# A graph layer on one core: folding tables of sums by accumulating transfers, and another order of the prologue

## The chip, the cores and the metric

The kernel runs on one core of a Trainium2 chip. The time is that of one execution on the device, in microseconds (us). Six units matter: TensorE (PE; its weight loads are listed as PEld), VectorE (DVE), ScalarE (ACT), GpSimd (POOL or Pool), SyncE (SP, which here issues plain transfers) and the 16 DMA engines.

## The reference, cut to what matters

A layer of a graph network over 6250 nodes with 64 features and 200000 edges:

```python
h = maximum(layernorm(x), 0)
msg = maximum(concat([h[dst], edge_attr]) @ W1a + b1a, 0) @ W1b + b1b
summed = segment_sum(msg, src, 6250)          # per node
counts = segment_sum(1, src, 6250)
agg = summed / maximum(counts, 1)
out = x + maximum(concat([h, agg]) @ W2a + b2a, 0) @ W2b + b2b
```

The edges are sorted by `dst`, and `src` is random. W1b is applied after the sum (it is linear), so the kernel sums the rows of the inner `maximum` and an edge count: 65 numbers per node.

## The kernel before, in words

**Layout.** Node n lies in partition n // 50, column n % 50 (`NT` = 50 columns); 13 turns of 4 columns (`NTURNS`, `NPG`) walk over them. `xs` holds x, `xc` a second array of that shape, `dense` the sums of the dense edges, 65 words per column.

**Prologue.** SP loads dst_row (the node ids of the edges' targets by group, 115 partitions), the first 16 columns of x, the weights, the bias rows, src_row (115 partitions), src_col (128 partitions), then the other 34 columns of x (lines 432 to 441). Pool makes constants, clears `dense` (L595), casts src_row (L599), writes `dense` four times into the tables of sums in DRAM (L593), and copies the iota (L604). ScalarE casts dst_row (L777). DVE makes the turn tables (L940 to L944), the smallest target of each group (L951, the minima), which SP sends through DRAM to have them on all partitions, and later the largest (L958, the maxima).

Then a software pipeline runs over the 13 turns; `pipelined` gives each engine a list of stages with their leads, and each engine works it off in that order, so it is the order of the work. DVE: norm, rstd, square_sum, centre, row_sum and p_keep (leads 2 to 6, p_keep 0; L994, L989, L985, L979, L975, L1000). ScalarE: h_keep, square, root, high, mid (L796, L785, L790, L800, L804). TensorE: transposes (L1461) and p_rows (L1468), that is h @ W1a's upper half into PSUM. Pool: rest (L615) and low (L619). `p_keep` adds the bias row b1a to p while it moves it from PSUM to `xc`; high, rest, mid and low cut p into three bf16 parts, which SP stores as the table of p in three pieces. ScalarE turns src_col into floats (L809) in turn 5.

After the turns DVE computes the lane and the bucket of each dense edge's source (L1014 to L1019, five operations on 920 columns), ten masks (L1023), and with TensorE the ranks of the edges within their buckets (L1038), from which a flag says that the fast path fits. All engines then wait for the flag.

**Main loop.** 115 groups of 1024 dense edges and 108 of 768 sparse ones. TensorE computes z (L1513, L1519), routes the dense edges' rows by one-hot matmuls (L1549) and sums them into nodes (L1563); DVE adds these to `dense` (L1139, each time one bucket of 5 columns; the ten buckets are finished in order during the last five cycles). Pool scatters the sparse groups' rows with add into four tables of sums in DRAM (L626), the last 12 tiles into tables 0 and 1 only (`LATE`, `KEPT`).

**Epilogue.** Table 3 is loaded into `xc` while the loop still runs (L533), table 2 into the work area (L535). After the last sum DVE adds table 3 onto `dense` (L1147), SP loads tables 0 and 1 in five chunks (L544), Pool adds tables 1 and 2 onto table 0 (L766, L768), DVE adds `dense` (L1407). Then the second pipeline over 13 turns: counts, inverse, mean (L1411, L1416, L1422), transposes (L1689), hidden layer (L1695, L1697), a base with the biases for nodes that have edges (L906, L1704, L912), sum and maximum (L1429, L900), second layer (L1711), result (L1433), and the store in three parts.

The order of its DVE stages is set by one line of the kernel before, and the loads of the tables by another:

```python
pipelined([(3, add_dense), (3, counts), (3, inverse), (1, hidden_sum), (3, mean_of), (0, result)])
sp.wait_ge(summed, done(PER * DENSE))   # then load_sums per chunk, tables 0 and 1
```

Of the kernel before, what the change touches and what calls it, by code (L numbers as in the profile page):

```python
# [6 lines left out]
P = 128  # L7
# [46 lines left out]
CONSTS = 18  # L54
POWER_STEP = 1 << 23
# [93 lines left out]
def gnn_kernel(nc, x, e_t, e_rows, src_col, dst_col, src_row, dst_row, weights, row_biases, out):  # L149
# [5 lines left out]
    with ExitStack() as ctx:  # L155
# [52 lines left out]
        assert (TABLES - 1) * NTP * W <= AREA  # L208
# [7 lines left out]
        free = MACRO * BUCKETS * RW // 2 if MACROS % 2 else 0  # L216
        tab = [words(a, NTP * W) for a in ((0 if free else NTP * W), free + (1 if free else 2) * NTP * W, free)]
        assert NTP * W <= BUCKETS * MACRO * RW // 2
        early_tab = xc[:].rearrange("p t d -> p (t d)")[:, 0:NT * W]
        total = tab[0].rearrange("p (t w) -> p t w", w=W)  # L220
# [15 lines left out]
        iota_f = words(at + 2 * DT + DT // 2, DT)  # L236
        key = words(0, DT)
        earlier_b = sb("earlier_b", [P, TURNS, P], bf16)
        turn_i = stage[:, 0:TURNS].bitcast(i32)
        turn = stage[:, TURNS:2 * TURNS]  # L240
        wrap = stage[:, 2 * TURNS:3 * TURNS]
        order_i = stage[:, 16:16 + 2 * P].bitcast(i32)
        order = stage[:, 16 + 2 * P:16 + 3 * P].bitcast(i16)
# [98 lines left out]
        def halves(kind, g):  # L342
# [5 lines left out]
        sums_in = [sem(f"sums_in{c}") for c in range(len(CHUNKS))]  # L348
# [24 lines left out]
        high_ready, rest_ready, mid_ready, low_ready = sems("high_ready rest_ready mid_ready low_ready")  # L373
# [7 lines left out]
        table_done, early_in, half_in, early_added = sems("table_done early_in half_in early_added")  # L381
        gidx_ready = sems("gidx_ready_s gidx_ready_d")
        dsum_ready, dpick_ready, dsidx_ready, dense_ended, sums_done = sems(
            "dsum_ready dpick_ready dsidx_ready dense_ended sums_done")

        tables_in, pool_part, pool_sum, added, xb_ready, pads_ready = sems("tables_in pool_part pool_sum added xb_ready pads_ready")
# [31 lines left out]

        def pipelined(stages):


            for t in range(-max(lead for lead, _ in stages), NTURNS):
                for lead, stage in stages:
                    if 0 <= t + lead < NTURNS:
                        stage((t + lead) % 2, t + lead)

        with nc.Block() as block:

            @block.sync
            def _(sp):  # L430
                x_rows = x.rearrange("(p t) d -> p t d", t=NT)
                sp.dma_start(row_i[0], dst_row).then_inc(rows_in[0], 16)
                for k, (m, n) in enumerate(X_PARTS):
                    a, b = cols(m, n)
                    sp.dma_start(xs[:, a:b, :], x_rows[:, a:b, :]).then_inc(x_in[k], 16)
                    if k == 0:
# [3 lines left out]
                        sp.dma_start(row_i[1], src_row).then_inc(rows_in[1], 16)  # L440
                        sp.dma_start(ids_i, src_col).then_inc(src_in, 16)
# [95 lines left out]
                sp.wait_ge(sums_done, 1)  # L537
                sp.wait_ge(summed, done(PER * DENSE))
                sp.wait_ge(slots_ready, done(DENSE))

                def load_sums(c, m, n):
                    a, b = (k * W for k in cols(m, n))
                    for t in range(KEPT):
                        sp.dma_start(tab[t][:, a:b],  # L544
                                     sums[t][0:REAL, :].rearrange("(p t) w -> p (t w)", t=NT)[:, a:b]
                                     ).then_inc(sums_in[c], 16)
# [1214 lines left out]
```

## Time and profile before

| | us |
|---|---|
| median of three runs | 1448.33 (1445.06 to 1450.76) |
| the profiled execution | 1445.55 |
| its span (first to last instruction) | 1443.7 |
| busy: PE, DVE, POOL, ACT | 1347.3, 1340.7, 1107.6, 858.9 |
| mean granted TensorE clock | 0.980 |

The profile is of one execution; times in it count from the span's start. A timeline row gives start, duration, engine, line and operation, output and inputs; "x4" stands for four instructions merged into the row, with the time from the first's start to the last's end, and the bracket at the end for the idle time before it and what ended that. The granted clock is a share of full speed: 1.00 is 2.4 GHz, 0.50 is 1.2 GHz.

### The profile page before, as it was taken

The page shows a single profiled execution, that of the slowest core. Times are in us where ns is not written, and L with a number is a line of the kernel's source. Part 1 is how long each engine was busy: PE and PEld are TensorE (multiplying, and loading weights), DVE is VectorE, ACT ScalarE, POOL GpSimd, SP SyncE. Part 2 cuts the span into 40 slices and gives each one's busy share as a digit, 9 for nine tenths or more (in the row PEclk, how much of TensorE's full clock was granted, in tenths as well). Part 3 has the DMA queues.
Part 4 walks back from the last instruction along what each step waited for, and adds up shares of the span by engine and source line. Part 5 has one row for each costly group of instructions (what it writes and reads, how often), then busy time and mean ns, then how long its engine had stood idle before and what let it go on. Part 6 is the DMA issues. An engine that isn't in the chain of part 4 may idle for free. (4 is left out here: it accounts for less than half of the span.)

```text
span 1443.7 us, 66451 instructions
## 1 busy us (share of the span) xinstructions
PE 1347.3 (93%) x27502; PEld 1295.7 (90%) x27502; DVE 1340.7 (93%) x4194; ACT 858.9 (59%) x1853; POOL 1107.6 (77%) x737
## 2 busy tenths in 40 slices
PE   1667899999999999999999999999999999999967
PEld 1456899999999999999999999999999999999965
DVE  6889899999999899999999999999999999999877
ACT  2427566666666666666666566656666666666605
POOL 3527888887888878887788868888688887888744
PEclk9589999999999999999999999999999999999989
DMA  7737566776677657776677757776677776767352
GB/s 223 269 70 148 101 117 118 126 124 116 118 127 127 112 113 128 123 133 101 125 126 125 125 103 128 122 128 118 114 131 118 120 127 118 117 122 121 48 146 74
DMA packets 224935, 178.59 MB, mean 124 GB/s; under 512 B 149616, under 2 KB 191726, under 8 KB 223479
## 3 DMA queue, kind: packets, MB, share of 16 engines
q1 hardware_dynamic: 130324, 145.66, 38.2%
q0 software_dynamic: 94304, 28.63, 27.8%
q8 instruction: 218, 3.57, 1.0%
q14 instruction: 89, 0.73, 0.2%
HBM read 140.88 MB, written 33.31 MB: 121 GB/s over the span
## 5 line engine op out<-in xcount | busy, mean ns | idle before, releaser
L626 POOL DMA_INDIRECT sums<-vv,sidx x648 | 1045.3, 1613 | 275.2 <-issue 180.5
L854 ACT ACTIVATE area<-rank_ps 64x392 bf16<-64x392 f32 x1150 | 563.9, 490 | 140.7 <-PE rank_ps L1549 115.3
L1563 PE MATMUL rank_ps<-area 128*128 128x65 bf16 x17250 | 625.6, 193 | 7.1 <-issue 4.1
L1563 PEld LDWEIGHTS rank_ps<-area 128*128 128x128 bf16 x17250 | 597.4, 98 | 23.8 <-issue 10.7
L1549 PE MATMUL rank_ps<-r_d,oh 128*128 128x196 bf16 x4600 | 495.8, 249 | 16.2 <-DVE oh L1117 7.3
L1549 PEld LDWEIGHTS rank_ps<-r_d,oh 128*128 128x128 bf16 x4600 | 380.1, 96 | 29.4 <-issue 8.3
L1132 DVE TENSOR_SCALAR area<-iota,local 128x640 bf16<-128x640 int16 x1150 | 393.2, 406 | 4.1
L1117 DVE TENSOR_SCALAR oh<-iota,rank 128x640 bf16<-128x640 int16 x920 | 310.9, 407 | 7.2 <-PE rank_ps L1549 5.7
L831 ACT ACTIVATE r_d<-z_ps 128x512 f32<-128x512 f32 x247 | 147.6, 597 | 78.4 <-PE z_ps L1519 73.4
L842 ACT ACTIVATE vv<-c_ps 128x396 f32<-128x396 f32 x108 | 54.1, 501 | 226.9 <-PE c_ps L1538 225.2
L1139 DVE TENSOR_TENSOR dense<-rank_ps,dense 128x325 f32<-128x325 f32 x230 | 112.1, 487 | 45.5 <-PE rank_ps L1563 44.9
L1513 PE MATMUL z_ps<-wts,et_d 128*128 128x128 f32 x920 | 132.3, 287 | 0.0
L1085 DVE TENSOR_TENSOR r_s<-r_s 128x384 f32<-128x384 f32 x216 | 119.9, 555 | 3.7
L1074 DVE TENSOR_SCALAR same<-ids_s,srcf 128x128 bf16<-128x128 int16 x648 | 118.6, 278 | 0.0
L1513 PEld LDWEIGHTS z_ps<-wts,et_d 128*128 128x128 f32 x920 | 113.4, 194 | 0.0
L1513 PE MATMUL z_ps<-wts,et_s 128*128 128x128 f32 x648 | 100.3, 291 | 1.2 <-issue 1.0
L1513 PEld LDWEIGHTS z_ps<-wts,et_s 128*128 128x128 f32 x648 | 82.5, 194 | 2.0 <-issue 1.6
L1538 PE MATMUL c_ps<-r_s,same 128*128 128x64 bf16 (+1 forms) x1944 | 81.2, 193 | 2.7 <-issue 1.4
L831 ACT ACTIVATE r_s<-z_ps 128x384 f32<-128x384 f32 x108 | 52.8, 489 | 44.8 <-PE z_ps L1519 43.8
L1538 PEld LDWEIGHTS c_ps<-r_s,same 128*128 128x128 bf16 x1944 | 68.3, 97 | 5.0 <-issue 3.8
L1096 DVE TENSOR_TENSOR r_d<-r_d 128x512 f32<-128x512 f32 x98 | 67.2, 685 | 1.7
L1067 DVE TENSOR_SCALAR hots_s<-ids_s,basew 128x384 bf16<-128x384 int16 x216 | 65.1, 342 | 0.9 <-issue 0.8
(193 smaller groups left out, 769.5 us busy)
## 6 DMA issues: line engine op xcount, KB each, us to landing
ids_s<-ids SPq DMA_DIRECT2D x216, 192.0 KB
et_d<-in_e_t SPq DMA_DIRECT2D x115, 256.0 KB
ids_d<-ids SPq DMA_DIRECT2D x115, 256.0 KB
et_s<-in_e_t SPq DMA_DIRECT2D x108, 192.0 KB
sums<-vv,sidx POOLq DMA_INDIRECT x648
sums<-dense POOLq DMA_DIRECT2D x4, 1657.5 KB
wp_s<-p_table SPq DMA_DIRECT2D x216, 15.8 KB
wp_d<-p_table SPq DMA_DIRECT2D x115, 15.8 KB
```

Of the source, the lines that this page charges most:

```text
L626: nc.gpsimd.indirect_dma_start(out=sums[t][:, :], out_offset=bass.IndirectOffsetOnAxis(ap=index, axis=0), in_=rows, in_offset=None, comput ...
L831: nc.scalar.activation(rows3(kind, g)[:, :, PARTS[r]:PARTS[r] + D], z, ACT.Relu).then_inc(split_ready[kind], 1)
L854: ins = nc.scalar.activation(routed[on, t.div(MACRO).mod(2), first:second + 1:second - first, t.mod(MACRO), :], bank[on, :, :], ACT.Copy)
L1074: ins = nc.vector.tensor_scalar(same[:, g.mod(2), k, :], ids_s[:, g.mod(SR), 0, k * P:(k + 1) * P], srcf[:, column_of(S, g, k):column_of(S ...
L1085: nc.vector.tensor_tensor(r3[S][:, :, PARTS[r + 1]:PARTS[r + 1] + D], r3[S][:, :, at:at + D], halves(S, g)[:, :, at:at + D], ALU.subtract) ...
L1117: ins = nc.vector.tensor_scalar(oh1[:, k, :], iota[:], pos[:, bass.ds(t.value(k * DENSE), 1)], None, ALU.is_equal)
L1132: nc.vector.tensor_scalar(oh2[:, g, :], iota[:], local[:, n.mod(2), g:g + 1], None, ALU.is_equal).then_inc(nodes_ready, 1)
L1139: nc.vector.tensor_tensor(part, l2_ps[h][:, 0:BW], part, ALU.add).then_inc(summed, 1)
L1513: nc.tensor.matmul(z_ps[kind][:, j * P:(j + 1) * P], et[kind][:, slot, j * P:(j + 1) * P], wts[:, C_W1A_BOT:C_W1A_BOT + P], start=j == 0, ...
L1538: t = nc.tensor.matmul(c_ps[b][:, k * R:k * R + n], same[:, b, k, :], halves(S, g)[:, k, PARTS[r]:PARTS[r] + n], start=r == 0, stop=r == 2)
L1549: ins = nc.tensor.matmul(l1_ps[f % 2][:, i * RW:(i + 1) * RW], oh1[:, k, block * P:(block + 1) * P], halves(DN, t)[:, k, :], start=k == si ...
L1563: ins = nc.tensor.matmul(l2_ps[h][:, u * W:u * W + w], oh2[:, g, u * P:(u + 1) * P], rows[:, PARTS[r]:PARTS[r] + w], start=g % MACRO == 0 ...
```

## The change

In the epilogue the four tables are no longer loaded and added by engines. Pool issues transfers that read a slice of a table in DRAM and add it onto `dense` in place (`accum_op`), in three slices of 10, 20 and 20 columns (`FOLDS`). Each waits for the one before it on its slice (`folded[c]`), the first one for the sums of the slice's buckets. Tables 2 and 3 are folded onto slices 0 and 1 as soon as Pool has issued its last scatter, tables 0 and 1 after their scatters have landed, and then all four onto slice 2. The early loads, Pool's adds, `add_early` and `add_dense` go; `counts` makes maximum and reciprocal once per slice.

In the prologue x is loaded first, in three parts, then weights, bias rows, the rest of x, src_col, dst_row, src_row. The clearing of `dense` and the iota copy move to ScalarE. Lanes and buckets move from DVE to Pool (six operations, ahead of src_row's cast and of the writes of the tables). The turn tables, the minima and the maxima on DVE move into the pipeline, at row_sum of turns 11, 7 and 9; the cast of dst_row moves into ScalarE's. The bias row is added by a matmul of ones with a row that is zero in all partitions but one; `high` reads PSUM, `p_keep` subtracts high from PSUM, and Pool's `rest` goes. The leads of DVE's stages grow by one.

```diff
-X_PARTS = [(0, 4), (4, NTURNS)]
+X_PARTS = [(0, 2), (2, 6), (6, NTURNS)]
-CHUNKS = [(0, 1), (1, 3), (3, 6), (6, 9), (9, NTURNS)]
+FOLDS = [(0, 10), (10, 30), (30, NT)]
...
+        def folds_of(m):
+            return 1 + next(c for c, (_, last) in enumerate(FOLDS) if min((m + 1) * NPG, NT) <= last)
...
             def _(sp):
-                sp.dma_start(row_i[0], dst_row).then_inc(rows_in[0], 16)
                 for k, (m, n) in enumerate(X_PARTS):
                     a, b = cols(m, n)
                     sp.dma_start(xs[:, a:b, :], x_rows[:, a:b, :]).then_inc(x_in[k], 16)
-                    if k == 0:
+                    if k == 1:
                         sp.dma_start(wts[:], weights).then_inc(w_in, 16)
                         sp.dma_start(rowb[:].rearrange("p b d -> p (b d)"), row_biases.to_broadcast([P, 2 * D])
                                      ).then_inc(rowb_in, 16)
-                        sp.dma_start(row_i[1], src_row).then_inc(rows_in[1], 16)
-                        sp.dma_start(ids_i, src_col).then_inc(src_in, 16)
+                sp.dma_start(ids_i, src_col).then_inc(src_in, 16)
+                sp.dma_start(row_i[0], dst_row).then_inc(rows_in[0], 16)
+                sp.dma_start(row_i[1], src_row).then_inc(rows_in[1], 16)
...
-                sp.wait_ge(table_done, 1)
-                sp.dma_start(early_tab, sums[TABLES - 1][0:REAL, :].rearrange("(p t) w -> p (t w)", t=NT)).then_inc(early_in, 16)
-                sp.wait_ge(summing, done(BUCKETS * (DENSE - MACRO)))
-                sp.dma_start(tab[2][:, 0:NT * W], sums[2][0:REAL, :].rearrange("(p t) w -> p (t w)", t=NT)).then_inc(half_in, 16)
...
+                def fold(t, c, nth):
+                    first, last = FOLDS[c]
+                    part = slice(first * W, last * W)
+                    if nth:
+                        pool.wait_ge(folded[c], 16 * nth)
+                    else:
+                        pool.wait_ge(summed, done(PER * DENSE - (NT - last) // UNITS))
+                    pool.dma_start(dense[:, part], sums[t][0:REAL, :].rearrange("(p t) w -> p (t w)", t=NT)[:, part],
+                                   accum_op=ALU.add).then_inc(folded[c], 16)
...
                     cycles(cycle)
+                    early = range(KEPT, TABLES)
+                    for t in early:
+                        pool.wait_ge(scattered[t], 16 + 16 * len(range(t, OPEN, TABLES)))
+                    for nth, t in enumerate(early):
+                        fold(t, 0, nth)
+                        fold(t, 1, nth)
                     for k in range(KEPT):
                         t, before = table_of(SPARSE * TILES[S] + SPILL - 1 - k)
                         pool.wait_ge(scattered[t], 32 + 16 * before)
+                    for t in range(KEPT):
+                        fold(t, 0, TABLES - KEPT + t)
+                        fold(t, 1, TABLES - KEPT + t)
+                    for nth in range(TABLES):
+                        fold(nth, 2, nth)
...
-                pipelined([(3, h_keep), (7, square), (6, root), (1, high), (0, mid), (0, indices)])
+                pipelined([(3, h_keep), (7, square), (6, root), (1, high), (0, mid), (7, indices)])
...
                 def row_sum(b, m):
-                    if m == 1:
+                    if m == 2:
+                        bias_row()
+                    if m == 7:
+                        narrowest()
+                    if m == 9:
                         widest()
+                    if m == 11:
+                        turns()
...
                 def p_keep(b, m):
-                    dve.wait_ge(p_raw, done(m + 1))
+                    dve.wait_ge(high_ready, done(m + 1))
                     nc.vector.tensor_tensor(xc[:, bass.ds(m * NPG, NPG), :],
                                             z_ps[b][:, 0:NPG * D].rearrange("p (t d) -> p t d", d=D),
-                                            rowb[:, 0:1, :].to_broadcast([P, NPG, D]), ALU.add).then_inc(p_ready, 1)
+                                            parts[:, bass.ds(m * NPG, NPG), 0, :], ALU.subtract).then_inc(p_ready, 1)
...
-                pipelined([(2, norm), (3, rstd), (4, square_sum), (5, centre), (6, row_sum), (0, p_keep)])
+                pipelined([(3, norm), (4, rstd), (5, square_sum), (6, centre), (7, row_sum), (0, p_keep)])
...
                 def counts(b, m):
+                    for c, (first, last) in enumerate(FOLDS):
+                        if folds_of(m) > c >= (folds_of(m - 1) if m else 0):
+                            last = NTP if last == NT else last
+                            dve.wait_ge(folded[c], 16 * TABLES)
+                            nc.vector.tensor_scalar(stat[:, 1, first:last], total[:, first:last, D], 1.0, None,
+                                                    ALU.max).then_inc(counts_ready, 1)
+                            dve.wait_ge(counts_ready, c + 1)
+                            nc.vector.reciprocal(stat[:, 2, first:last], stat[:, 1, first:last]).then_inc(inverse_ready, 1)
...
-                pipelined([(3, add_dense), (3, counts), (3, inverse), (1, hidden_sum), (3, mean_of), (0, result)])
+                pipelined([(3, counts), (1, hidden_sum), (3, mean_of), (0, result)])
...
-                        t = nc.tensor.matmul(z_ps[b][:, j * P:(j + 1) * P], ht[:, bass.ds(m * HALF + j * P, P)],
-                                             wts[:, C_W1A_TOP:C_W1A_TOP + P], start=True, stop=True)
+                        nc.tensor.matmul(z_ps[b][:, j * P:(j + 1) * P], ht[:, bass.ds(m * HALF + j * P, P)],
+                                         wts[:, C_W1A_TOP:C_W1A_TOP + P], start=True, stop=False)
+                        t = nc.tensor.matmul(z_ps[b][:, j * P:(j + 1) * P], ones[:], bias_once, start=False, stop=True)
                     t.then_inc(p_raw, 1)
```

The operations on Pool that take the place of DVE's L1014 to L1019 are the same expressions, with the one that multiplies and adds cut in two.

## Rows read from the trace of the kernel before

**Rows 1.** The page: busy tenths of TensorE in 40 equal slices.

```profile
PE   1667899999999999999999999999999999999967
```

**Rows 2.** Busy by stretch (us, each engine's busy time, granted clock, DMA share, GB/s).

```profile
4.00:14.00 10.00, 0.00 (x0) 0.00 (x0) 4.72 (x12) 0.20 (x1) 4.73 (x8) 1.00 1.01 246
14.00:26.00 12.00, 0.66 (x2) 0.29 (x2) 10.46 (x23) 5.48 (x11) 2.91 (x3) 1.00 0.34 140
...
30.00:34.00 4.00, 3.11 (x13) 2.74 (x14) 3.99 (x16) 1.75 (x6) 0.00 (x0) 1.00 1.00 416
...
38.00:48.00 10.00, 8.35 (x30) 5.93 (x30) 10.00 (x31) 7.68 (x25) 7.54 (x12) 0.50 0.92 374
...
50.00:54.00 4.00, 4.00 (x20) 4.00 (x20) 1.81 (x5) 3.30 (x10) 4.00 (x7) 0.50 0.74 279
...
69.00:80.00 11.00, 9.26 (x124) 6.84 (x121) 10.18 (x9) 0.00 (x0) 0.00 (x0) 1.00 0.23 67
```

**Rows 3.** DMA issues of the start: size each, us from issue to landing.

```profile
area<-in_dst_row SPq DMA_DIRECT2D x1, 805.0 KB
...
srcf<-in_src_col SPq DMA_DIRECT2D x1, 784.0 KB, 21.9
...
wts<-in_weights SPq DMA_DIRECT2D x1, 385.0 KB, 14.3
```

**Rows 4.** Timeline of the start: DVE's chain, one ScalarE step, Pool's copy.

```profile
13.80 2.21 DVE L951 TENSOR_REDUCE glow<-area 115x1 f32<-115x1024 int32 x2 [3.79 <-DMA area<-in_dst_row]
...
27.16 0.96 POOL L604 CAST area<-area 128x920 f32<-128x920 int32 x1
29.69 0.42 DVE L975 TENSOR_REDUCE stat<-xs 128x4 f32<-128x256 f32 x1 [4.64 <-DMA xs<-in_x]
...
42.86 0.41 DVE L994 TENSOR_TENSOR stage<-xc,stat 128x256 f32<-128x256 f32 x1
...
43.58 0.67 DVE L979 SCALAR_TENSOR_TENSOR xc<-stat,xs 128x256 f32<-128x256 f32 x1
...
44.80 0.40 ACT L800 ACTIVATE area<-xc 128x256 bf16<-128x256 f32 x1
44.84 0.41 DVE L994 TENSOR_TENSOR stage<-xc,stat 128x256 f32<-128x256 f32 x1
...
54.22 0.98 DVE L1014 TENSOR_SCALAR oh<-srcf 128x920 f32<-128x920 f32 x1
...
60.51 4.00 DVE L1023 TENSOR_SCALAR area<-area 128x920 bf16<-128x920 bf16 x10
...
84.84 1.62 PE L1513 MATMUL z_ps<-wts,et_s 128*128 128x128 f32 x6 [0.56 <-issue]
```

**Rows 5.** Timeline of the loop's end: early load, TensorE's idle time, last scatter, last add.

```profile
1367.90 0.33 SPq L533 DMA_DIRECT2D xc<-sums  x1
...
1376.06 9.11 PE L1563 MATMUL rank_ps<-area 128*128 128x64 bf16 x272 [1.49 <-issue]
...
1389.70 1.63 POOL L626 DMA_INDIRECT sums<-vv,sidx  x1 [0.30 <-issue]
...
1397.52 0.50 DVE L1139 TENSOR_TENSOR dense<-rank_ps,dense 128x325 f32<-128x325 f32 x1 [1.78 <-PE rank_ps L1563]
```

**Rows 6.** Timeline of the epilogue: the means of turns 2 and 7.

```profile
1411.63 0.52 DVE L1422 TENSOR_TENSOR stage<-area,stat 128x256 f32<-128x256 f32 x1
...
1424.21 0.41 DVE L1422 TENSOR_TENSOR stage<-area,stat 128x256 f32<-128x256 f32 x1
```

**Rows 7.** Transfers: Pool's table writes, their first bytes, a small load, scatters 1380 to 1395.

```profile
24.72 2.45 POOL L593 DMA_DIRECT2D sums<-dense  x4
...
26.00:26.25 0.25, 0.00 (x0) 0.00 (x0) 0.00 (x0) 0.00 (x0) 0.25 (x2) 1.00 1.63 570
...
area<-sums SPq DMA_DIRECT2D x2, 130.0 KB, 2.6
...
q0 software_dynamic: 864, 0.20, 23.1%
```

More of the change, by code:

```diff
@@ L213, in words @@
             return area[0:parts, first:first + n]
[L216 to L220, printed above, removed]
+        total = dense[:].rearrange("p (t w) -> p t w", w=W)
         n_routed, n_oh2 = MACRO * BUCKETS * RW, BUCKETS * LOCAL // 2
@@ L347, in gnn_kernel @@
         x_in = [sem(f"x_in{k}") for k in range(len(X_PARTS))]
-        sums_in = [sem(f"sums_in{c}") for c in range(len(CHUNKS))]
+        folded = [sem(f"folded{c}") for c in range(len(FOLDS))]
         rows_in = [sem(f"rows_in{r}") for r in range(2)]
@@ L610, in of_turn @@
                     return parts[:, bass.ds(m * NPG, NPG), c, :]
-                def rest(b, m):
-                    pool.wait_ge(high_ready, done(m + 1))
-                    turn = xc[:, bass.ds(m * NPG, NPG), :]
-                    nc.gpsimd.tensor_tensor(turn, turn, of_turn(m, 0), ALU.subtract).then_inc(rest_ready, 1)
                 def low(b, m):
@@ L619, in low @@
                     nc.gpsimd.tensor_tensor(of_turn(m, 2), xc[:, bass.ds(m * NPG, NPG), :], of_turn(m, 1), ALU.subtract).then_inc(low_ready, 1)
[L621 removed]
+                pipelined([(0, low)])
                 pool.wait_ge(consts_ready, CONSTS)
@@ L755, in _ @@
                     pool.wait_ge(dsrc_in, 16 * DENSE)
-                    pool.sem_inc(table_done, 1)
-                pool.sem_inc(sums_done, 1)
-                pool.sem_inc(pool_part, START)
-                pool.sem_inc(pool_sum, START)
-                pool.wait_ge(pads_ready, TABLES - 1)
-                pool.wait_ge(half_in, 16)
-                for m in range(NTURNS):
-                    part = bass.ds(m * (NPG * W), NPG * W)
-                    pool.wait_ge(tables_in, done(m + 1))
-                    nc.gpsimd.tensor_tensor(tab[0][:, part], tab[0][:, part], tab[1][:, part], ALU.add).then_inc(pool_part, 1)
-                    pool.wait_ge(pool_part, done(m + 1))
-                    nc.gpsimd.tensor_tensor(tab[0][:, part], tab[0][:, part], tab[2][:, part], ALU.add).then_inc(pool_sum, 1)
+                    for t in range(TABLES):
+                        fold(t, 0, t)
+                        fold(t, 1, t)
+                    for t in range(TABLES):
+                        fold(t, 2, t)
             @block.scalar
@@ L961, in widest, with turns @@
                     nc.vector.tensor_reduce(wides[:], wide[:], AX.X, ALU.add).then_inc(wides_ready, 1)
+                def turns():
+                    dve.wait_ge(consts_ready, CONSTS)
+                    power = power_i[:].bitcast(f32).rearrange("p (a b) -> p a b", a=1).to_broadcast([P, TILES[S], 1])
+                    dve.wait_ge(ones_ready, 7)
+                    nc.vector.tensor_copy(r3[S][:, :, W:R], power).then_inc(ones_ready, 1)
+                    step(nc.vector.tensor_scalar(wrap, turn, P - 0.5, -float(P), ALU.is_gt, ALU.mult))
+                    step(nc.vector.tensor_tensor(turn, turn, wrap, ALU.add))
+                    for r in range(TURNS):
+                        nc.vector.tensor_scalar(earlier_b[:, r, :], order[:, r * TURN_P:r * TURN_P + P], turn[:, r:r + 1], None,
+                                                ALU.is_gt).then_inc(turns_ready, 1)
                 def of(m, k):
@@ L1139, in add_sums @@
                     nc.vector.tensor_tensor(part, l2_ps[h][:, 0:BW], part, ALU.add).then_inc(summed, 1)
-                def add_early(k):
-                    if k == 0:
-                        dve.wait_ge(early_in, 16)
-                    part = slice(k * PER * BW, (k + 1) * PER * BW)
-                    dve.wait_ge(summed, done(PER * (DENSE - MACRO + k + 1)))
-                    nc.vector.tensor_tensor(dense[:, part], dense[:, part], early_tab[:, part], ALU.add).then_inc(early_added, 1)
                 def add_bias():
@@ L1291, in fast @@
                     cycles(cycle)
-                    for m in range(MACRO):
-                        add_early(m)
                 def general():
@@ L1391, in general @@
                     cycles(cycle)
-                    for m in range(MACRO):
-                        add_early(m)
                 fit = dve.value_load(fits_i[0:1, 0:1], min_val=0, max_val=1)
```

140 lines of the change are left out of this document (57 added, 83 removed).

## The prediction, made before the changed kernel was run

> **What bounds the kernel now.** I read the page first. TensorE is busy 9 tenths or more in all but the first five and the last two of 40 slices (1, 6, 6, 7, 8 and 6, 7) [rows 1]; slices 3 to 5 are the loop before its sums set in. The main loop is not touched by the change, so the question is what the two ends of the span are worth: 84.8 us before the first z matmul of the loop [rows 4] and 45.7 us after S, the last add of dense sums (1397.52 + 0.50 = 1398.0, to the end of the span at 1443.7) [rows 5].
>
> Next, busy time by stretch for the start [rows 2], with the sizes of its loads [rows 3]. From 4 to 14 us all DMA engines are busy and 246 GB/s come in; from 14 to 26 us only a third are, at 140 GB/s, since what is left then is the row ids on 115 partitions. DVE's first real work waits until 13.80 for dst_row, and it stops again until 29.69 for the second part of x, which is last in the queue [rows 4]. From there DVE is the pace: one turn (norm, reciprocal, square sum, centre, row sum, p_keep) takes 1.97 us (L994 at 42.86, next at 44.84), then lanes and buckets L1014 to L1019 (54.22 to 60.51), masks L1023, ranks, flag, and the loop at 84.84 [rows 4]. All of this is one chain on DVE: what is taken off it before 60.51 moves the loop forward, until another load is late.
>
> Third, the timeline of the end. After S come five adds of an early table, loads of two tables, a Pool add of three tables, a DVE add, and then 13 turns at about 2.3 to 2.5 us: the mean of turn 2 is at 1411.63, that of turn 7 at 1424.21 [rows 6].
>
> All sums are made against the profiled execution: 1445.55 us, span 1443.7 with 1.85 around it. The median of the runs is 1448.33 (1445.06 to 1450.76), 2.8 above, so the difference is carried over to the median. About 0.5% (7.2 us) is what a measurement of this kernel can tell from no change.
>
> **Prologue.** (1) Ahead of dst_row there now stand x 1600 KB, weights 385, bias rows 64 and src_col 784, 2.90 MB: at 246 GB/s from about 3 us that is 14.8; dst_row, 0.82 MB at 140 GB/s, adds 5.9; with about 0.7 to land, 21.4. src_row follows at about 27.3 [rows 2, 3]. x itself is in by about 10. So DVE does the first seven row sums early and then stops at the new place of the minima (row_sum of turn 7) until 21.4. Behind that wait stand all thirteen p_keep and all masks. The zeroing of dense, now on ScalarE, and the iota copy there (about 4 us, before the first square) are hidden by this same wait; without it they would cost those 4.
>
> (2) From 21.4: minima and two small ops 2.4 (L951), row sum and p_keep 0.7: 24.5 for turn 0. In the new order p_keep waits for ScalarE's high, which stands behind square and root of the centre that DVE has just made. By the rows: norm to centre 0.72, centre 0.41 where Pool does not hold it up, from the end of centre (44.25) to the end of L800 (45.20) 0.95, p_keep 0.33: 2.4 a turn instead of 1.97 [rows 4]. Six turns: 14.4. The maxima (2.75, as the minima and three small ops) and the turn tables (about 1.45) now stand inside turns 2 and 4, and hide 0.6 each of that wait: 3.0 net. That is 41.9. The last six turns have no row sums: before, 20 matmuls in 4.00 us at six a turn, 1.2 to 1.3 each [rows 2]: 49.7.
>
> (3) The bias now goes through TensorE: four more passes a turn, 10 instead of 6. With the granted clock at 0.50 a pass took 0.20 (50 to 54 us) to 0.28 (38 to 48 us) [rows 2], so 2.0 to 2.8 a turn, beside a DVE turn of 2.4; in the last six turns it is on the path, 6 x 4 x 0.20 = 4.8 if the clock stays at 1.2 GHz, next to nothing at 2.4 GHz. I take a quarter, 1.2, because at the same busy share as from 38 to 48 us (0.84) the stretch from 69 to 80 was granted 1.00 [rows 2]. p_keep ends at 50.9.
>
> (4) Lanes and buckets (6.3 us) leave DVE. On Pool they are five passes like L604 (0.96) and one with two inputs, some 7 us from about 17 to 25 [rows 4]; needed at 50.9, so free with 25 us of cover. Then masks start at 50.9 instead of 60.51: **-9.6**, and the rest of the chain to the loop (24.3 us) is unchanged. Late next could be: the zero writes (issued at about 30, 6.6 MB, done by about 46), the bases (asked for at 24 instead of 16, but their queue is then nearly empty), the last table store and the id and window loads on SP, which follow Pool's low and so come some 9 us earlier too. Each has about 10 us in hand; if src_row were that late, the mask step would wait for its cast.
> Bounds: dst_row 2 us earlier and no TensorE cost, -12.8; dst_row 2 us later and TensorE pacing eleven turns at 2.8 from 24.5, -3.
>
> **End of the main loop.** The loads of two whole tables at 1367.90 and 1371.70 go. Beside them TensorE stood idle 1.5 us for nothing visible, just before 1376.06, and Pool's scatters ran late, the last at 1389.70 [rows 5]. The first may come back, or return with the new transfers: 0 to -1.6, taken at **-0.8**. The second lets Pool finish at about S - 10 instead of S - 6.7.
>
> **Epilogue.** Three slices of the nodes (10, 20 and 20 of 50 columns), four tables each, each transfer waiting for the one before it on its slice. The nodes of slices 0 and 1 are summed by about S - 9.5, so folding starts at about S - 9. Slice 1 takes four folds f in a row; the first fold of slice 2 lands about 1.1 after them, and three more follow: slice 2 is complete at S - 9 + 7f + 1.1. Turn 7 needs it; counts and the wait before mean 0.9, and from the mean of turn 7 to the end was 1443.7 - 1424.21 = 19.5 [rows 6], which the cheaper DVE turn does not shorten, because a turn goes round through TensorE and ScalarE. So the end stands at S - 9 + 7f + 1.1 + 20.4, against S + 45.7: a difference of **7f - 33.2**. Everything hangs on f, an accumulating load of 666 KB, which the trace does not have. From below: a Pool transfer moves its first bytes 1.3 after its issue (24.72 to 26.0), and a load of 130 KB lands 2.6 after issue with 0.3 for its bytes [rows 7], so about 2.0 is fixed; 666 KB at 416 GB/s [rows 2] is 1.6: f = 3.6, and 7f - 33.2 = -8. From above: the scatter-adds moved 0.20 MB in 23.1% of 15 us on 16 engines, 3.6 GB/s per engine [rows 7]; at that f = 13.6, +62. They are runs of 260 B, though, and a fold has runs of 5200 B, like the loads of the tables; so I stay near the lower end, but with the bytes counted twice, as dense must be fetched as well as the table: 2.0 + 3.2 = 5.2, **+3.2**.
> The Trainium skill (Collectives: The Full Stack, The bandwidth ceiling: the fold count and why AG ≠ RS ≠ AR) says of adding transfers that they need two source reads on one ring and run at about half a copy's rate. By that rule the sum stays as it is; by the plain loads' row alone it would be 11 us lower; no run here shows such a transfer with long runs.
>
> **Sum:** -9.6 - 0.8 + 3.2 = -7.2: 1438.4 for a profiled execution like this one, **1441** for the median.
>
> **Rivals.** (A) The add costs no bandwidth, f = 3.6: -9.6 - 0.8 - 8.0 = -18.4, 1430. For it: the loads of long runs in the trace are near full rate; against it: the second fetch. (B) Slower: seven folds in series become the bound of the end. From f = 7.3 (666 KB in 5.3 us, 126 GB/s) the loss is over 0.5%; at f = 8 it is +22.8 - 10.4 = +12.4, 1461. For it: the scatter-adds, the only adds in the trace, are far slower per byte than loads; against it: their runs are short. (C) TensorE at 1.2 GHz paces the prologue, which then gives 4.2: -4.2 - 0.8 + 3.2, 1446.5. For it: clock 0.50 from 38 to 54 us at busy shares of 0.84 and 1.00 [rows 2]; against it: the full clock of 69 to 80 us, and that more passes make the engine busier. (D) x first does nothing, since DVE stops for dst_row anyway: that is in the sum already; what is left if dst_row lands no earlier than 26 is -5, 1445.7.
>
> **How the numbers follow.** Forecast 0.40, and it lies on the line between faster and same: half each. A 0.22, all faster. B 0.18, all slower. C and D 0.20: same 0.16, faster 0.04. So faster 0.46, same 0.36, slower 0.18. The range reaches from A with a little more prologue, 1428, to B's f = 7.6, 1458; beyond that I leave some 0.15.
>
> **What would show it.** In the changed profile: the minima at about 21; masks at 51 and the first loop matmul at 75; a centre to p_keep gap of about 1; granted clock and matmul time in the 30s and 40s (C); no idle TensorE near the end of the loop; folds spaced by f on Pool's queue, and DVE standing still before the counts of turn 7. If masks start after 57 the prologue part is wrong; if the folds are under 4.2 or over 6.5 apart, the epilogue part is.

## The result: the start came forward, the folds took back twice that

The changed kernel is slower: 1454.12 us (1450.25 to 1456.47, 10 runs) against 1446.75 (1443.57 to 1450.76, 10 runs), a ratio of 1.005 with an interval of 1.0036 to 1.0063, so some 7 us lost where 7 were forecast to be won. The two profiled executions show the same: a span of 1450.4 us after, 1443.7 before, +6.7.

The timeline of the changed kernel's start (VectorE, TensorE, then Pool; columns as in [rows 4]):

```profile
19.91 2.21 DVE L945 TENSOR_REDUCE glow<-area 115x1 f32<-115x1024 int32 x2 [3.57 <-DMA area<-in_dst_row]
...
25.54 2.26 DVE L1006 TENSOR_TENSOR stage<-xc,stat 128x256 f32<-128x256 f32 x1
...
32.83 1.12 DVE L1006 TENSOR_TENSOR stage<-xc,stat 128x256 f32<-128x256 f32 x1
...
52.95 1.17 DVE L1032 TENSOR_SCALAR area<-area 128x920 bf16<-128x920 bf16 x2
...
77.46 0.77 PE L1504 MATMUL z_ps<-wts,et_s 128*128 128x128 f32 x2 [0.56 <-issue]
```

```profile
16.97 1.84 POOL L580 TENSOR_SCALAR oh<-srcf 128x920 f32<-128x920 f32 x1 [10.81 <-ACT srcf L807]
18.90 3.32 POOL L582 TENSOR_SCALAR oh<-oh 128x920 f32<-128x920 f32 x1
...
24.93 2.58 POOL L586 TENSOR_TENSOR oh<-oh,srcf 128x920 f32<-128x920 f32 x1
...
28.70 3.34 POOL L590 TENSOR_SCALAR area<-area 128x920 bf16<-128x920 f32 x1
31.99 1.67 POOL L593 CAST ids_s<-area 115x1792 int16<-115x1792 int32 x1
```

The masks start at 52.95 instead of 60.51 and the loop's first matmul at 77.46 instead of 84.84 [rows 4]: 7.4 us. What does not look like the forecast is Pool: its lanes last from 16.97 to 32.04, and while they run one of VectorE's norms (L1006) takes 2.26 us instead of the 0.41 of L994 in [rows 4]; the norm at 32.83, beside the cast of src_row that follows the lanes on Pool, takes 1.12.

The timeline of its end (VectorE's last sum and the places where it stands still, then Pool's last scatter and folds):

```profile
1386.71 0.50 DVE L1148 TENSOR_TENSOR dense<-rank_ps,dense 128x325 f32<-128x325 f32 x1 [2.76 <-PE rank_ps L1554]
1400.86 0.17 DVE L1406 TENSOR_SCALAR stat<-dense 128x10 f32<-128x10 f32 x1 [13.65 <-DMA dense<-sums]
1405.62 0.18 DVE L1406 TENSOR_SCALAR stat<-dense 128x20 f32<-128x20 f32 x1 [3.54 <-DMA dense<-sums]
1428.88 0.18 DVE L1406 TENSOR_SCALAR stat<-dense 128x22 f32<-128x22 f32 x1 [11.15 <-DMA dense<-sums]
```

```profile
1374.12 1.56 POOL L613 DMA_INDIRECT sums<-vv,sidx  x1 [0.78 <-DMA sums<-vv,sidx]
...
1377.39 0.97 POOL L667 DMA_DIRECT2D dense<-sums  x1 [0.72 <-DVE dense L1148]
...
1399.40 1.75 POOL L667 DMA_DIRECT2D dense<-sums  x2 [4.44 <-DMA dense<-sums]
1409.27 0.87 POOL L667 DMA_DIRECT2D dense<-sums  x1 [8.12 <-DMA dense<-sums]
1415.97 0.85 POOL L667 DMA_DIRECT2D dense<-sums  x1 [5.83 <-DMA dense<-sums]
1422.53 0.86 POOL L667 DMA_DIRECT2D dense<-sums  x1 [5.71 <-DMA dense<-sums]
```

S, the end of the last dense add, is at 1387.2 here, 10.8 earlier than the 1398.0 of [rows 5]. The end of the span is S + 63.2 instead of S + 45.7: +17.5. The counts are made once per slice, so their three rows are the moments at which the slices were complete, and VectorE stood 13.65, 3.54 and 11.15 us for them. Busy time by stretch says what the rest did meanwhile (columns as in [rows 2]):

```profile
1390.00:1400.00 10.00, 0.00 (x0) 0.00 (x0) 0.00 (x0) 0.00 (x0) 2.28 (x4) 0.50 0.90 158
1400.00:1410.00 10.00, 7.37 (x25) 5.75 (x26) 2.69 (x9) 3.50 (x9) 1.88 (x3) 0.50 0.75 134
1410.00:1420.00 10.00, 8.77 (x52) 6.43 (x51) 4.04 (x12) 6.25 (x16) 0.99 (x2) 1.00 0.68 106
1420.00:1430.00 10.00, 0.00 (x0) 0.00 (x0) 1.09 (x5) 0.30 (x1) 0.86 (x1) 0.69 0.55 97
```

In the first and the last of these rows, for nearly 20 us, only the DMA engines worked (and Pool issued). So the balance of the two profiles is -7.4 for the start, -3.4 within the loop (S moved by 10.8, the loop's first matmul by 7.4), +17.5 for the end: +6.7.

### The profile page after: what moved, and what is told of

It reads as the page before. It is cut to its first block and busy times, and to the rows that moved or that the text cites. A ratio compares the mean times of both kernels' runs of the same rounds, so it can differ in the third digit from the quotient of the medians.

```text
span 1450.4 us, 66461 instructions
## 1 busy us (share of the span) xinstructions
PE 1359.1 (94%) x27554; PEld 1306.7 (90%) x27554; DVE 1319.4 (91%) x4150; ACT 860.5 (59%) x1854; POOL 1099.2 (76%) x714
## 5 line engine op out<-in xcount | busy, mean ns | idle before, releaser
L1554 PEld LDWEIGHTS rank_ps<-area 128*128 128x128 bf16 x17250 | 597.1, 98 | 20.3 <-issue 6.4
L1529 PEld LDWEIGHTS c_ps<-r_s,same 128*128 128x128 bf16 x1944 | 68.6, 97 | 5.1 <-issue 4.6
```

The lines of the kernel that those rows point to most:

```text
L1529: t = nc.tensor.matmul(c_ps[b][:, k * R:k * R + n], same[:, b, k, :], halves(S, g)[:, k, PARTS[r]:PARTS[r] + n], start=r == 0, stop=r == 2)
L1554: ins = nc.tensor.matmul(l2_ps[h][:, u * W:u * W + w], oh2[:, g, u * P:(u + 1) * P], rows[:, PARTS[r]:PARTS[r] + w], start=g % MACRO == 0 ...
```

## The experiments

Thirteen profiled executions are compared below by four numbers from their timelines: the loop's first matmul, from there to the 211th of the 230 dense adds, from that add to S, and from S to the end. The early loads and the folds begin only after the 211th add. A ratio is against runs of the kernel before on the same chip. The chips differ: the median of the kernel before is 1446.75 in the runs of the result, 1441.40 on the chip of x1 to x4, 1440.01 on that of x5 to x9, 1444.56 on that of x10 and x11, and 1445.66 on that of x12, so the second column is best compared within a chip.

| | first matmul | to add 211 | add 211 to S | S to end |
|---|---|---|---|---|
| before | 84.84 | 1242.3 | 70.9 | 45.7 |
| after | 77.46 | 1239.1 | 70.7 | 63.2 |
| x1 new prologue only | 76.99 | 1238.5 | 73.0 | 45.9 |
| x2 folds only | 84.63 | 1233.0 | 69.5 | 63.6 |
| x3 plain loads as folds | 77.95 | 1236.9 | 69.2 | 45.6 |
| x4 lanes on VectorE | 77.41 | 1232.6 | 71.5 | 58.8 |
| x5 four slices | 76.14 | 1235.5 | 71.8 | 52.0 |
| x6 old order of loads | 90.89 | 1238.1 | 71.2 | 45.9 |
| x8 paced early loads | 77.17 | 1237.4 | 68.6 | 51.6 |
| x9 and minima later | 77.23 | 1237.9 | 69.4 | 49.1 |
| x10 lanes in gaps | 74.64 | 1238.9 | 69.0 | 46.1 |
| x11 before, again | 84.01 | 1239.9 | 71.0 | 45.7 |
| x12 folds onto a table | 73.09 | 1243.0 | 72.7 | 48.2 |

**The two halves apart.** x1 is the changed kernel with the epilogue of the kernel before, x2 the kernel before with the new epilogue (x2 is the reverse of this diff, on the other prologue):

```diff
-FOLDS = [(0, 10), (10, 30), (30, NT)]
+CHUNKS = [(0, 1), (1, 3), (3, 6), (6, 9), (9, NTURNS)]
-                        fold(t, 0, nth)
...
+                sp.dma_start(early_tab, sums[TABLES - 1][0:REAL, :]...).then_inc(early_in, 16)
...
-                pipelined([(3, counts), (1, hidden_sum), (3, mean_of), (0, result)])
+                pipelined([(3, add_dense), (3, counts), (3, inverse), (1, hidden_sum), (3, mean_of), (0, result)])
```

> The prologue of the changed kernel with the epilogue of the kernel before. Theory (the prologue gives 7.4 us, the folds take back 17.5): masks start at about 53, the first loop matmul at about 77.5, S (the last add of dense sums) between 1387 and 1391, and the end at S + 45.7, so a span of 1433 to 1436 and a time of about 1439 (ratio 0.994 to 0.996). Rival (the loop or the old loads swallow the earlier start, since they are paced by something else): S stays at 1395 to 1398 and the time within 2 us of the kernel before.

> The folds alone, with the prologue of the kernel before. Theory: first loop matmul at 84.8 as before, S at 1395 to 1398, slice 2 complete about S + 41.7 and the end about S + 63, so a span of 1458 to 1461 and a ratio of 1.010 to 1.012. Rival (the folds are late only because the changed prologue shifted Pool's work against the loop): the end at S + 50 or less, ratio below 1.004.

x1: 1436.22 us, ratio 0.9966 (0.9953 to 0.9979), by the ratio 4.9 us faster. x2: 1453.74, ratio 1.0097 (1.0077 to 1.0118), 14.0 slower, with slice 2 complete at S + 41.6. The two ratios together make 1.0063, at the upper end of the interval of the whole change, so within their intervals the halves add up, and the folds are late without the new prologue too. x1's theory held for the start (76.99) and S (1388.49), not quite for the ratio; the gain is smaller than the 7.4 us of the start. x2's theory held for the start and the folds, but S came at 1387.1 and not between 1395 and 1398: its main loop was shorter, which is taken up below.

**What the add costs.** x3 leaves out `accum_op` only:

```diff
-                    pool.dma_start(dense[:, part], ..., accum_op=ALU.add).then_inc(folded[c], 16)
+                    pool.dma_start(dense[:, part], ...).then_inc(folded[c], 16)
```

> The changed kernel with the folds as plain loads onto the same place, issued by Pool in the same order with the same waits; it leaves out all the additions of tables (the last table stands in place of the sums). Theory (the price is in the add, which fetches the destination as well): a plain transfer of 650 KB lands 3.6 to 4.2 us after its issue instead of 6.4, slice 2 is complete by about S + 25 and the end comes at about S + 46, a span of 1432 to 1436. Rival (the price is in issuing from Pool and waiting twelve times in a row, whatever is moved): landings of 5.5 us and more, the end at S + 58 or later.

Pool's issues of slice 2 in x3, a chain of plain loads (the first row also holds the last load of slice 1):

```profile
1389.57 1.06 POOL L667 DMA_DIRECT2D dense<-sums  x2 [2.60 <-DMA dense<-sums]
1395.99 0.53 POOL L667 DMA_DIRECT2D dense<-sums  x1 [5.37 <-DMA dense<-sums]
1400.61 0.53 POOL L667 DMA_DIRECT2D dense<-sums  x1 [4.09 <-DMA dense<-sums]
1405.09 0.53 POOL L667 DMA_DIRECT2D dense<-sums  x1 [3.95 <-DMA dense<-sums]
```

Alone on its queue a plain load of 650 KB follows the last one by 4.62 and 4.48, a fold by 6.70 and 6.56. That is more than the 3.6 to 4.2 of the theory, but far from the 5.5 of its rival. The queue's line in the DMA view (packets, MB, share of 16 engines) says why, first for the changed kernel from 1390 to 1430, then for x3 from 1389 to 1410:

```profile
q0 software_dynamic: 1214, 4.90, 71.5%
```

```profile
q0 software_dynamic: 749, 3.41, 50.1%
```

4.90 MB in 71.5% of 16 engines' 40 us is 10.7 GB/s per busy engine; 3.41 MB in 50.1% of 21 us is 20.3. The folds moved at 0.53 of the plain loads' rate. x3 ends at S + 45.6, no better than the 45.7 of the old epilogue: in this run, with the add free, folding only drew level.

**Fixed time or bytes.** x5 cuts the last slice:

```diff
-FOLDS = [(0, 10), (10, 30), (30, NT)]
+FOLDS = [(0, 10), (10, 30), (30, 40), (40, NT)]
                     for nth in range(TABLES):
                         fold(nth, 2, nth)
+                        fold(nth, 3, nth)
```

> The changed kernel with the last slice cut in two (30 to 40 and 40 to 50), the two chains of four folds issued in turn, so that one's fixed time lies beside the other's bytes. Theory (a fold of 650 KB is about 2 us fixed and 4.4 of bytes): a round of two half folds takes 4.4 to 5 instead of 6.5, the last fold lands 4 to 6 us earlier against S than in the changed kernel, and the end comes at S + 57 to S + 59. Rival (the transfers are bounded by bytes alone, there is no fixed time to hide): rounds of 6 to 6.6 and the end at S + 62 or later.

Pool's issues of slice 2 (every second one of the chain) and VectorE's counts of the last two slices in x5:

```profile
1399.36 0.85 POOL L667 DMA_DIRECT2D dense<-sums  x1 [5.50 <-DMA dense<-sums]
...
1404.31 0.85 POOL L667 DMA_DIRECT2D dense<-sums  x1 [2.48 <-DMA dense<-sums]
...
1409.30 0.85 POOL L667 DMA_DIRECT2D dense<-sums  x1 [1.64 <-DMA dense<-sums]
```

```profile
1414.06 0.17 DVE L1408 TENSOR_SCALAR stat<-dense 128x10 f32<-128x10 f32 x1 [4.38 <-DMA dense<-sums]
1421.10 0.16 DVE L1408 TENSOR_SCALAR stat<-dense 128x12 f32<-128x12 f32 x1
```

A round of 650 KB takes 5.0 instead of 6.6, as the theory said, and the last slice is waited for no more. The end, S + 52.0, is better than expected, mostly because this run's folds of slices 0 and 1 stood earlier against S: slice 1 was complete at S + 14.0, and at S + 18.4 in the changed kernel. In x4 (below) it was complete at S + 14.2 and the end came at S + 58.8, so the cut is worth some 6.8. The time, of one run, is 1438.11 beside 1440.01 for before.

**Lanes on Pool or on VectorE.** x4 takes Pool's six operations out and puts the five of the kernel before back behind VectorE's turns:

```diff
-                nc.gpsimd.tensor_scalar(by_tile(lane), source, 1.0 / NT, middle, ALU.mult, ALU.add).then_inc(lane_step, 1)
...
-                dve.wait_ge(lane_step, 6)
+                step(nc.vector.tensor_scalar(by_tile(lane), source, 1.0 / NT, middle, ALU.mult, ALU.add))
...
```

> The changed kernel with lanes and buckets on VectorE after the turns, as before, and not on Pool. Theory (Pool's fifteen us of lanes hold VectorE's turns up by about 5 us, so that the move netted only about 1): no norm or row sum of the turns over 0.6 us because of Pool's lanes, last p_keep at about 47.5 to 49, masks at 53.5 to 55.5, first loop matmul at 78 to 80. Rival (the move is worth the whole 6.3 us): last p_keep at 52.6 as in the changed kernel, masks at 59, first loop matmul at 83.5.

VectorE in x4: the norm beside the now quiet Pool, first lane operation, masks; then TensorE's start:

```profile
25.34 0.41 DVE L988 TENSOR_TENSOR stage<-xc,stat 128x256 f32<-128x256 f32 x1
...
48.88 0.98 DVE L1013 TENSOR_SCALAR oh<-srcf 128x920 f32<-128x920 f32 x1
...
54.47 3.17 DVE L1022 TENSOR_SCALAR area<-area 128x920 bf16<-128x920 bf16 x10
```

```profile
77.41 1.62 PE L1494 MATMUL z_ps<-wts,et_s 128*128 128x128 f32 x6 [0.56 <-issue]
```

The same norm takes 0.41, the turns end at 48.96 instead of 53.03, the lanes then cost 5.6 in line, and the loop starts 0.05 us earlier than in the changed kernel, and earlier than the theory's 78 to 80. The masks come 1.5 later and the loop does not: Pool has finished by then, and the ten masks take 3.17 instead of the 4.11 that they take beside its last operations (as in x6 and x10 below), and the ranks behind them take 0.6 less. Moving the lanes to Pool was worth nothing that can be told from the 76.1 to 78.0 at which the other kernels with this prologue start their loop. (The end of x4 is nearer to S because its folds were issued earlier against S; that is not part of this question.)

**The order of the loads.** x6 is x1 with the loads as before:

```diff
-X_PARTS = [(0, 2), (2, 6), (6, NTURNS)]
+X_PARTS = [(0, 4), (4, NTURNS)]
...
+                sp.dma_start(row_i[0], dst_row).then_inc(rows_in[0], 16)
...
```

> The changed prologue with the epilogue of the kernel before, but the loads in the old order: dst_row first, x in two parts, its 34 columns last. Theory (what moved the loop is that x is there early; all of the gain hangs on the order of the loads): VectorE waits at row sum of turn 4 until about 29.7, the last p_keep ends at 56 to 61, and the first loop matmul comes at 81 to 86, so all or most of the 7.4 us are gone. Rival (x first does nothing, the gain is the shorter chain of VectorE): first loop matmul at 77 to 79.

VectorE in the timeline of x6, the first row sum of the second part of x, and the masks:

```profile
26.50 0.42 DVE L1004 TENSOR_REDUCE stat<-xs 128x4 f32<-128x256 f32 x1 [6.67 <-DMA xs<-in_x]
...
66.11 4.11 DVE L1049 TENSOR_SCALAR area<-area 128x920 bf16<-128x920 bf16 x10
```

The second part of x is waited for until 26.50 and the masks start at 66.11, 13.6 later than in x1; the loop starts at 90.89, later than the theory's 81 to 86. The new pipeline with the old order is 6 us worse than the kernel before: without the new order of the loads nothing of the gain is left. What the new order would give the old pipeline no run shows.

**The early loads, and the minima.** x8 is x1 with the two table loads of [rows 5] in five pieces, each issued when the one before it had landed; x9 also has the minima at turn 9 and the maxima at 10:

```diff
-                sp.dma_start(early_tab, sums[TABLES - 1][0:REAL, :]...).then_inc(early_in, 16)
+                for c in range(PIECES):
...
+                    sp.dma_start(early_tab[:, a:b], sums[TABLES - 1][0:REAL, :]...[:, a:b]).then_inc(early_in, 16)
+                    sp.wait_ge(early_in, 16 * (c + 1))
...
-                    if m == 7:
+                    if m == 9:
                         narrowest()
```

> The changed prologue with the epilogue of the kernel before, the two early table loads cut into five pieces each, and each piece issued when the one before it has landed. Theory (the two whole tables at full DMA rate starve what TensorE waits for near the end of the loop: 2.6 us of idle TensorE and a lower clock behind it): no idle time of TensorE over 0.5 us between 1355 and the last sums, S 2.5 to 4 us earlier against the start of the loop than with whole tables, the end at S + 45.7, ratio 0.993 to 0.995. Rival (TensorE's idle time there has nothing to do with the loads): the same 2 to 3 us of idle time, ratio 0.9966 as with whole tables.

> As the run with paced loads, and the minima at row sum of turn 9 instead of 7 (the maxima at turn 10). Theory (VectorE's stop of 3.6 us for dst_row is on the path of everything up to the loop): no idle VectorE at the minima, the last p_keep and the masks 3 to 3.6 us earlier (masks at 49 to 50), first loop matmul at 73.5 to 74.5, ratio 0.990 to 0.993. Rival (another thing is as late: src_col's casts, Pool's lanes or the bases through DRAM): masks at 52 or later, or masks early and the first loop matmul still at 76.5 to 77.5.

Near the end of the loop x1, with whole tables, has TensorE's idle time of 1.88 for nothing visible (its timeline), and a lower granted clock around it (busy by stretch); x8 has neither. The other kernels with whole tables stood idle there, too (before 1.49, x6 0.49 and 1.61, x11 0.96), but at a granted clock of 1.00, so the lower clock is of x1 alone. The fences are x1's timeline, x1's stretches and x8's:

```profile
1368.14 19.81 PE L1591 MATMUL rank_ps<-area 128*128 128x64 bf16 x580 [1.88 <-issue]
```

```profile
1365.00:1370.00 5.00, 2.93 (x69) 2.74 (x66) 2.19 (x7) 0.00 (x0) 1.37 (x2) 0.84 0.38 76
1370.00:1375.00 5.00, 5.00 (x137) 4.94 (x135) 2.81 (x8) 0.00 (x0) 4.39 (x3) 0.82 0.24 17
```

```profile
1365.00:1370.00 5.00, 5.00 (x161) 4.81 (x157) 4.07 (x14) 0.00 (x0) 2.88 (x2) 1.00 0.52 90
1370.00:1375.00 5.00, 5.00 (x156) 4.79 (x155) 3.97 (x14) 0.00 (x0) 3.60 (x3) 1.00 0.63 130
```

x8's last stretch to S is 68.6, x1's 73.0, but the last pieces were so late that the tables after S came late too (first issued at S + 6.6, in x1 at S + 0.1; end at S + 51.6): ratio 0.9964 (0.9950 to 0.9978), nothing gained over x1. x9 reached 0.9948 (0.9934 to 0.9961), short of its theory. Its minima no longer wait, and yet its masks start at 52.49, x1's at 52.55, as the rival said. VectorE was busy instead, held up by Pool's lanes, here at one norm of x9:

```profile
25.70 2.39 DVE L1030 TENSOR_TENSOR stage<-xc,stat 128x256 f32<-128x256 f32 x1
```

**Pool quiet.** x10 takes the lanes off Pool and puts one operation ahead of p_keep in each of turns 5, 6, 7, 10 and 11; the minima stay at turn 9 as in x9, and the early loads have two pieces in flight:

```diff
+LANES_AT = (5, 6, 7, 10, 11)
...
                 def p_keep(b, m):
+                    if m in lanes:
+                        step(lanes[m]())
                     dve.wait_ge(high_ready, done(m + 1))
...
+                    if c > 1:
+                        sp.wait_ge(early_in[c % 2], 16 * (c // 2))
```

> The changed prologue without Pool's lanes: VectorE computes lanes and buckets, one operation ahead of p_keep in turns 5, 6, 7, 10 and 11, where it waits for ScalarE; minima at row sum of turn 9; the epilogue of the kernel before with the early loads in five pieces, two in flight. Theory (Pool's work beside VectorE holds VectorE up, which is why moving the lanes and moving the minima each gained nothing; with Pool quiet the stop for dst_row is really on the path): no norm over 1 us between 16 and 27, last p_keep at 46 to 48.5, masks at 46.5 to 49, first loop matmul at 69.5 to 72.5, the early loads done before S and the end at S + 45.7, ratio 0.987 to 0.991. Rival (the table writes, ScalarE or the loads for the loop are as late, whatever VectorE does): masks at 51 or later, or masks early and the first loop matmul at 76 or later; ratio 0.993 to 0.996.

VectorE's masks in the timeline of x10:

```profile
50.18 4.11 DVE L1056 TENSOR_SCALAR area<-area 128x920 bf16<-128x920 bf16 x10
```

1434.39 us, ratio 0.9934 (0.9915 to 0.9953): some 10 us faster than before, and the lowest ratio here, though its interval overlaps x9's. The masks (row above) come 2.4 earlier than in x1 and the loop starts at 74.64; the masks lie between theory (46.5 to 49) and rival (51), the ratio in the rival's range. As the lanes left Pool and the minima moved at once, how the 2.4 divide between them is not shown; VectorE now waits for ScalarE up to the last turn. The early loads are done before S (end at S + 46.1), and TensorE's idle time beside them is 0.3.

**The kernel before once more.**

> The kernel before, unchanged, for a second profile. If the stretch from the flag to S differs between kernels by chance alone, it comes out anywhere from 1303 to 1313 us (the nine profiles so far), with the loop at 84.8 and the end at S + 45.7; if the kernel before always loses some 4 us more there than kernels with the new prologue, it is 1312 or more again.

Loop at 84.01, 1239.9 + 71.0 = 1310.9 to S: inside 1303 to 1313, close under 1312, so it does not decide.

**Folds onto a table.** x12 is x10 with another epilogue: table 3 is loaded early, table 2 folded onto it after the ninth of the last twelve scatters, tables 0 and 1 afterwards in four slices:

```diff
+                        if first + k == OPEN + TWO_AT:
+                            fold_two()
...
+                    pool.dma_start(early_tab[:, first:last], table(t)[:, first:last], accum_op=ALU.add).then_inc(folded[c], 16)
...
+                    nc.vector.tensor_tensor(dense[:, part], dense[:, part], early_tab[:, part], ALU.add).then_inc(added, 1)
```

> The prologue of the run with lanes in gaps; in the epilogue table 3 is loaded early in pieces, table 2 folded onto it while the loop still runs, tables 0 and 1 folded onto it in slices of 2, 3, 3 and 5 turns as soon as their scatters have landed, without waiting for any dense sum; VectorE adds the dense sums turn by turn. Theory (folds are bounded by their bytes, some 147 GB/s, and pay only where they run before S or faster than the turns use them): the 3.25 MB of tables 0 and 1 take 22 to 24 us from about S - 6, the first mean comes at S + 4 to S + 6 instead of S + 7.6, no turn waits long, the end at S + 42 to S + 44, ratio 0.990 to 0.993. Rival (each fold is late by itself, in whatever order): first mean at S + 8 or later and the end at S + 47 or later; or the folds beside the loop's end hold TensorE up by 3 us and more, and S against the flag is 1311 or later.

Pool's last scatter and first fold of tables 0 and 1 in x12, and VectorE's first add:

```profile
1382.75 1.53 POOL L607 DMA_INDIRECT sums<-vv,sidx  x1 [7.27 <-DMA sums<-vv,sidx]
1389.31 1.80 POOL L656 DMA_DIRECT2D xc<-sums  x2 [5.02 <-issue]
```

```profile
1399.08 0.43 DVE L1415 TENSOR_TENSOR dense<-dense,xc 128x260 f32<-128x260 f32 x1 [10.22 <-DMA xc<-sums]
```

The theory failed: 1439.87, ratio 0.9961 (0.9948 to 0.9975), x10's with the old epilogue 0.9934. The last scatter waits 7.27 for the one before it on its table, which was issued on Pool's DMA queue right behind the two halves of the fold of table 2; that it stood behind them is the likeliest reading and not tested. So the other folds start at S + 0.5 and not at S - 6, the first mean is at S + 11.1, and the last stretch to S takes 72.7 instead of x10's 69.0, with 2.0 of TensorE idle in it.

## Why the prediction was wrong

**The step that failed is the price of a fold and of a round of folds** ("f = 5.2, +3.2"). By its own formula, S - 9 + 7f + 1.1 + 20.4: the first fold of slice 1 was issued at 1377.39, S - 9.8, 0.8 early. Slice 1 was complete at 1405.62, 28.2 later, 7.06 a fold instead of 5.2: +7.4. In each of these rounds slice 0's 325 KB move on the same engines, and the sum counted their bytes nowhere; at the 6.5 of a fold of slice 2, which is alone, 5.2 of the 7.4 would be the fold's own price, but no run measures the two apart. Slice 2's first fold landed 3.65 later (1409.27) instead of 1.1: +2.5. Three more took 19.6, 6.5 each: +4.0. From there to the end were 21.6 instead of 20.4: +1.2. Together +14.3, and 3.2 + 14.3 is the 17.5 measured.

Of the 6.5 the doubling of the bytes was right: 10.7 against 20.3 GB/s per busy engine, which also refutes rival A. The Trainium skill's rule of half a copy's rate, which the page states for the adding phase of a collective (Collectives: The Full Stack, The bandwidth ceiling: the fold count and why AG ≠ RS ≠ AR) and on which nothing hung, agrees with these two numbers. Wrong were the two numbers beside it. The peak of 416 GB/s of [rows 2] is 26 per engine, and the plain loads of x3 moved 20.3; at that rate on 16 engines 650 KB of 1024 bytes (the prediction's 666 KB of 1000) take 2.0 us, and 3.9 at 10.7. The part that is not bytes, taken as 2.0 from a load of 130 KB [rows 7], is 4.55 - 2.0 = 2.5 by x3's plain loads. 2.5 + 3.9 is 6.4. The forecast's own mark ("over 6.5 apart") was reached. Rival B, given 0.18, named what came, seven folds in series as the bound of the end, though its f = 7.3 was not reached: the seven took (28.2 + 19.6) / 7 = 6.8. By the prediction's sum that is already 4.2 us slower than before, and the first fold of slice 2 and a prologue that gave 2.2 less came on top.

**The prologue (forecast -9.6, came -7.4).** dst_row at 19.91 (forecast 21.4), a turn of 2.40 where nothing disturbs it, and 24.5 from masks to loop (forecast 24.3) were right, and the last six turns took 7.7 and not 9.0; but the six before them took 22.3 and not 17.4. The loss is in part (4): "on Pool ... free". Pool needed 15 us and not 7, and held VectorE up; without it (x4) the turns end 4.1 earlier and the masks and ranks take 1.5 less, together the 5.6 that the lanes cost on VectorE. The Trainium skill (SBUF — State Buffer, SBUF: two separate sides) says that VectorE and GpSimd share a pair of ports which the one that starts first may hold alone until its instruction ends. The trace agrees: the norms took 2.26 and 2.39 beside Pool's lanes, 0.41 without, and the one of 25.54 ended 0.3 after Pool's operation of 24.93. The step left that out. Rival C did not come: the granted clock was 0.50 in the changed kernel, too, from 34 to 42 us, but a turn there stayed at 2.40; from 46 to 54 us it was 1.00 and the last p_keeps followed each other by 1.1. Rival D, that x first does nothing, is refuted by x6 (masks 13.6 later with x last).

**The end of the loop (forecast -0.8).** From the 211th add to S the kernels with whole early loads took 70.9, 73.0, 71.2 and 71.0 (mean 71.5), those with paced loads 68.6, 69.4 and 69.0 (mean 69.0), those with folds onto the sums in their place 70.7, 69.5, 69.2, 71.5 and 71.8 (mean 70.5); x12, with a paced load and folds onto it, took 72.7. So whole loads cost 2.5 against paced ones, and folds give 1.5 of it back, most of it where TensorE waits (0.3 to 2.7 us): -1.0, inside the 0 to -1.6 forecast. Each number is of one profile, and only the first two groups do not overlap. What TensorE waits for there no view shows.

**Not in the sum at all** is the rest of the -3.4: up to the 211th add, where nothing of the epilogue has begun, the stretch differs from 1232.6 to 1243.0 us between kernels, and by 9.3 between before and x2, which have the same prologue and the same loop. Part of that may be the chip: the median of the kernel before is 5.4 lower on x2's chip than in the runs of the result. But within each chip, too, the kernels with folds lie below those with the old epilogue: the changed kernel 3.2 below before, x2 to x4 at 1233.0, 1236.9 and 1232.6 under x1's 1238.5, x5 at 1235.5 under the 1237.4 to 1238.1 of x6 to x9. So it may be more than chance, though runs of the unchanged kernel on one chip lie as far apart as 1435.68 and 1443.73; what makes it was not found. Until it is, no single pair of profiles sizes a term to better than a few us, and x1's 4.9 against the 7.4 of its start stays open within that.

## What to carry to other kernels

An accumulating transfer moved here at half a plain load's rate, and a scatter issued behind one came late (x12); in a chain, price each link from a chain of its own kind (here 2.5 us plus its bytes) and add the bytes of everything that shares the engines. Work moved to Pool was not free beside a busy VectorE: look for VectorE instructions that grew longer. Whole loads beside the end of a loop went with 2.5 us more there than loads in pieces, and pieces two in flight were early enough as well (x10).

## What was not expected of the hardware

- Pool's 128x920 operations in fp32 took 1.01 to 3.34 us beside VectorE (a cast of that size beside an idle VectorE 0.96 [rows 4]), and VectorE's 0.41 us norm up to 2.39 beside them: both pay. VectorE's reductions beside the same operations kept their 0.38 to 0.41.
- An add from DRAM onto SBUF, issued by Pool in 650 KB and 325 KB, ran at 10.7 GB/s per busy DMA engine (changed kernel), the same chain of plain loads at 20.3 (x3).
- With two adding transfers of 0.8 MB issued ahead of it, a scatter landed so late that the next one on its table waited 7.27 us (x12).
- With both tables loaded whole TensorE stood idle, at the longest, for 0.96 to 1.88 us (before, x1, x6, x11); in x1, and there alone, it was granted 0.82 to 0.84 of its clock in the ten us around it. In pieces the longest was 0.26 (x8 to x10), and the clock 1.00 in the same stretch (x8).
